# A CIN recommendation tower on one core: the diagonal blocks of the gram step loaded by DMA from a DRAM copy, and the second tile split inside slot 0

**Profiler page.** How to read it: one execution, slowest core, us unless ns; L and a number is a source line. 1 busy time by engine, 2 the same in 40 slices (tenths; PEclk the granted TensorE clock), 3 DMA queues, 4 the chain that set the end, 5 groups by cost and what they waited for, 6 DMA issues and landing times.

```text
span 736.4 us, 13028 instructions
## 1 busy us (share of the span) xinstructions
PE 681.2 (93%) x5329; PEld 285.9 (39%) x5329; DVE 494.3 (67%) x468; ACT 337.9 (46%) x604; POOL 364.3 (49%) x388
## 2 busy tenths in 40 slices
PE   1358798989999999999999999999999999999998
PEld 0112233334434443344434443344434443344356
DVE  4007387885888558487888558487888558487960
ACT  1051445455555455355555455355555455354343
POOL 6777777777777572734757372734757000000000
PEclk9997899999999999999999999999999999999999
DMA  7038264665666526465666526465666526355600
GB/s 129 7 53 184 24 132 99 125 118 112 124 123 126 106 37 130 96 120 111 121 127 121 105 39 128 94 118 114 124 116 127 109 30 123 85 116 112 117 2 1
DMA packets 56584, 73.42 MB, mean 100 GB/s; under 512 B 16741, under 2 KB 23533, under 8 KB 56509
## 3 DMA queue, kind: packets, MB, share of 16 engines
q1 hardware_dynamic: 44237, 69.42, 47.8%
q0 software_dynamic: 12288, 3.17, 3.8%
HBM read 5.43 MB, written 0.01 MB: 7 GB/s over the span
## 4 chain that ended last, share of the span: by engine, by line
PE 86%; DVE 4%; ACT 3%; POOL 3%; issue 2%; DMA 1%; SPq 1%; ACTq 0%; DVEq 0%
PE acc L576 44%; PE acc L566 11%; PE ring L552 5%; PE misc L601 5%; PE ring L559 3%; DVE prod L468 3%; PE misc L610 3%; PE ring L628 3%; POOL emb L209 3%; PE misc L591 2%; PE misc L543 2%; PE ring L619 2%; PE misc L583 1%; PE ring L620 1%; SPq L191 1%
## 5 line engine op out<-in xcount | busy, mean ns | idle before, releaser
L468 DVE TENSOR_TENSOR prod<-ring,x1w 128x1024 f32<-128x1024 f32 x384 | 443.2, 1217 | 158.9 <-PE ring L552 148.4
L209 POOL DMA_INDIRECT emb<-in_table,idx x384 | 364.1, 948 | 205.7 <-issue 113.7
L576 PE MATMUL acc<-prod,w 128*64 128x512 f32 x1536 | 369.9, 606 | 7.1 <-DVE prod L468 4.9
L246 ACT ACTIVATE squares<-ring 120x1024 f32<-120x1024 f32 x96 | 98.1, 1024 | 182.8 <-PE ring L559 182.8
L576 PEld LDWEIGHTS acc<-prod,w 128*64 128x64 f32 x1536 | 97.4, 137 | 192.9 <-issue 131.5
L566 PE MATMUL acc<-squares,w 120*64 120x512 f32 x384 | 100.1, 610 | 1.2 <-ACT squares L246 1.2
L289 ACT ACTIVATE gram<-misc 128x416 f32<-128x416 f32 x64 | 55.6, 929 | 14.7 <-PE misc L601 13.7
L237 ACT ACTIVATE x0p<-misc 48x256 fp32r<-48x256 f32 x128 | 48.4, 378 | 20.3 <-PE misc L543 19.0
L559 PE MATMUL ring<-x0p,pair_sums 48*120 48x512 f32 x192 | 40.1, 415 | 11.4 <-ACT x0p L237 6.6
L552 PEld LDWEIGHTS ring<-x0p,wide 48*128 48x128 f32 x192 | 18.0, 184 | 78.7 <-issue 72.2
L552 PE MATMUL ring<-x0p,wide 48*128 48x512 f32 x192 | 48.3, 500 | 0.0
(11 more groups left out here) (66 smaller groups left out, 299.2 us busy)
## 6 DMA issues: line engine op xcount, KB each, us to landing
x1w<-x SPq DMA_DIRECT2D x256, 256.0 KB, 5.2
emb<-in_table,idx POOLq DMA_INDIRECT x384, 2.4
wt<-in_wt SPq DMA_DIRECT2D x1, 512.0 KB, 5.6
w<-in_w SPq DMA_DIRECT2D x1, 384.0 KB, 4.2
w<-in_w SPq DMA_DIRECT2D x2, 192.0 KB, 4.9
wt1a<-in_wt SPq DMA_DIRECT2D x1, 256.0 KB, 4.7
idx<-in_ids SPq DMA_DIRECT2D x1, 180.0 KB, 3.3
wt1b<-in_wt SPq DMA_DIRECT2D x1, 128.0 KB, 4.7
```

What stands on the lines that cost most here:

```text
L209: nc.gpsimd.indirect_dma_start(out=emb[:, t % 2, f, :], out_offset=None, in_=x["tables"][f], in_offset=bass.IndirectOffsetOnAxis(ap=idx[:, ...
L246: nc.scalar.activation(squares[:, c, :], ring[b][0:ONE].rearrange("p k c -> p (k c)"), ACT.Square)\
L468: nc.vector.tensor_tensor(prod[:, (STEPS * q + s) % NZ, :], ring[n % 2].rearrange("p k c -> p (k c)"), x1w[:, q % 2, h, :], ALU.mult).then ...
L576: m = nc.tensor.matmul(acc[q % 2][H * k:H * k + H, :], w1[:, h * FGS + f, :], z[:, k * BLK:(k + 1) * BLK], start=s == 0, stop=s == STEPS - 1)
```

**Timings so far.**

| | before |
|---|---|
| median of 3 runs | 739.5 us (738.34 to 740.41) |
| profiled execution, its own time | 738.15 us |
| its span | 736.4 us |
| mean granted TensorE clock | 0.986 |
| TensorE busy | 681.2 us, 93% |
| VectorE busy | 494.3 us, 67% |
| ScalarE busy | 337.9 us, 46% |
| DMA, mean rate | 100 GB/s |
| scaled diagonal copies on ScalarE | 128 of 440 ns |

**Computes.**

```python
e = jnp.stack([tbl_f[ids[:, f]] for f in range(24)], axis=1)      # [2048, 24, 16]
Xk, outs = e, []
for W in (W0, W1, W2):                                            # 64 maps each
    Wr = W.reshape(24, Xk.shape[1], 64)
    Xk = jnp.einsum('bfd,bhd,fho->bod', e, Xk, Wr)
    outs.append(Xk.sum(axis=2))
z = jnp.concatenate(outs, axis=1)                                 # [2048, 192]
h = jnp.concatenate([z, dense_ctx], axis=1)                       # [2048, 208]
h = jnp.maximum(h @ W_top1 + b_top1, 0.0)
h = jnp.maximum(h @ W_top2 + b_top2, 0.0)
y = h @ W_top3
```

**Change tried.** The diagonal blocks are no longer computed. ScalarE turns each gathered tile to (d, f) order (`turn_emb`), SyncE stores it to DRAM (`store_emb_t`), and four DMAs a slot (`load_diag`) write the 96-byte rows of x0 into the blocks of `diag`, which was zeroed once. The samples of a tile are dealt to the halves by even and odd (`order` in `turn`), and the copies out of the gram and of the first layer's sums put them back. The second tile is turned inside slot 0, after product 7, and block 2's first and third pair sums use the buffer `pair`.

```diff
-        collect = sb("collect", [128, 2, F], F32R)
+        emb_t = sb("emb_t", [TB, 2, D, F])
+        x0_rows = bass.AP(x["x0_rows"].tensor, 0, [[D * F, B], [1, D * F]])
@@ sync
+            def store_emb_t(t):
+                sp.wait_ge(emb_t_done, t + 1)
+                sp.dma_start(x0_rows[t * TB:(t + 1) * TB, :], emb_t[:, t % 2, :, :].rearrange("p d f -> p (d f)"))\
+                  .then_inc(emb_t_stored[t % 2], 16)
+            def load_diag(q):
+                t = q // 2
+                sp.wait_ge(emb_t_stored[t % 2], stores_of(t))
+                if q < 2:
+                    sp.wait_ge(pads_zeroed, 3)
+                else:
+                    sp.wait_ge(gram_ready, q - 1)
+                rows = x0_rows[q * SB:(q + 1) * SB, :].rearrange("(c b r) (d f) -> b (r d) c f", r=2, b=CB, f=F)
+                for b in range(CB):
+                    sp.dma_start(diag[b::CB, q % 2, :, b, 1:1 + F], rows[b]).then_inc(diag_in[q % 2], 16)
             for p in range(SLOTS):
                 load_x1w(p)
+                if p == 1:
+                    store_emb_t(0)
+                    store_emb_t(1)
+                if p >= 1:
+                    load_diag(p - 1)
+                if p % 2 == 1 and 3 <= p < SLOTS - 1:
+                    store_emb_t((p + 1) // 2)
+            load_diag(LAST)
@@ scalar
-            def diagonals(q):
...
+            def turn_emb(t):
+                act.wait_ge(gathered[t % 2], gathers_of(t))
+                if t >= 2:
+                    act.wait_ge(emb_t_stored[t % 2], stores_of(t - 2))
+                nc.scalar.activation(emb_t[:, t % 2, :, :], emb[:, t % 2].rearrange("p f d -> p d f"), copy).then_inc(emb_t_done, 1)
@@ scalar, copy_gram and copy_sum1
-                    gram[:, :, first:first + SB].rearrange("p f (c r b) -> p r c b f", r=2, b=CB)[:, part],
+                    gram[:, :, first:first + SB].rearrange("p f (c b r) -> p r c b f", r=2, b=CB)[:, part],
...
+                    for r in range(2):
+                        last = nc.scalar.activation(z0[:, k, r], rows[:, r], copy)
@@ vector, in a slot
-                    if s == 7 and q + 1 < SLOTS:
+                    if s == 7 and q == 0:
+                        split_lo(1)
+                    if s == (7 if q > 0 else 11) and q + 1 < SLOTS:
                         sum_x1(q + 1)
-                    if s == 11 and q == 0:
-                        split_lo(1)
-            nc.vector.memset(collect[:, :, :].bitcast(F32), 0.0).then_inc(pads_zeroed, 1)
+            nc.vector.memset(diag[:, :, :, :, :], 0.0).then_inc(pads_zeroed, 1)
@@ tensor, turn(t)
+                order = ident.rearrange("p (c b r) -> p c r b", r=2, b=CB)
...
-                                            parts[:, 2 * j:2 * j + 2, :].rearrange("b e p -> b (e p)").bitcast(F32), ident[:, :])
+                                            parts[:, 2 * j:2 * j + 2, :].rearrange("b e p -> b (e p)").bitcast(F32), order)
@@ tensor, in a slot
-            def collect_x0t(q):
-                for g in range(G):
-                    m = nc.tensor.matmul(misc[0][:, g * 2 * F:(g + 1) * 2 * F], x0p[:, q // 2 % 2, q % 2, g * 128:(g + 1) * 128],
-                                         collect[:, :, :].rearrange("p k f -> p (k f)"), start=True, stop=True)
-                m.then_inc(x0t_ready, 1)
             def gram_of(q):
+                pe.wait_ge(diag_in[q % 2], diags_of(q))
...
-                collect_x0t(q)
                 contract(q, 2)
                 contract(q, 3)
...
                 contract(q, 7)
+                if q == 0:
+                    turn(1)
...
                 contract(q, 10)
+                if q == 0:
+                    pe.wait_ge(turn_copied, 2)
+                    add_pairs(2, 0, None)
@@ tensor, after slot 0
-                    pe.wait_ge(diag_done, 1)
-                    turn(1)
                     pe.wait_ge(multiplied, products_of(2))
-                    sums_at_once(2, 0)
+                    add_pairs(2, 1, 0)
+                    layer1(2, 0)
+                    add_pairs(2, 2, None)
+                    layer1(2, 1)
+                    layer1(2, 2)
```

More of the change, by code:

```diff
@@ L127, in tower @@
         x2_copied, x2t_ready, x2t_copied = sem("x2_copied"), sem("x2t_ready"), sem("x2t_copied")
-        x0t_ready, diag_done = sem("x0t_ready"), sem("diag_done")
+        emb_t_done = sem("emb_t_done")
+        emb_t_stored = [sem(f"emb_t_stored{i}") for i in range(2)]
+        diag_in = [sem(f"diag_in{i}") for i in range(2)]
         gram_ready, gram_copied = sem("gram_ready"), sem("gram_copied")
@@ L136, in tower, with stores_of, diags_of @@
         LAST = SLOTS - 1
+        x0_rows = bass.AP(x["x0_rows"].tensor, 0, [[D * F, B], [1, D * F]])
+        def stores_of(t):
+            return 16 * (t // 2 + 1)
+        def diags_of(q):
+            return 16 * CB * (q // 2 + 1)
         def gathers_of(t):
@@ L207, in gather @@
                     pool.wait_ge(lo_done, t - 1)
+                    pool.wait_ge(emb_t_done, t - 1)
                 for f in range(F):
@@ L245, in square @@
                     act.wait_ge(x1_ready, p)
-                nc.scalar.activation(squares[:, c, :], ring[b][0:ONE].rearrange("p k c -> p (k c)"), ACT.Square)\
+                sums = (pair if b is None else ring[b])[0:ONE]
+                nc.scalar.activation(squares[:, c, :], sums.rearrange("p k c -> p (k c)"), ACT.Square)\
                     .then_inc(squared, 1)
@@ L305, in copy_sum1 @@
                 act.wait_ge(x1_summed, 8 * nb + 8)
-                z0 = z0d[0:H, nb * 512:(nb + 1) * 512].rearrange("p (q k b) -> p k q b", k=2, b=BB)
+                z0 = z0d[0:H, nb * 512:(nb + 1) * 512].rearrange("p (q k g b r) -> p k r q g b", k=2, r=2, b=CB, q=8)
                 for k in range(2):
-                    rows = sum1[H * k:H * k + H, nb * 8 * BB:(nb + 1) * 8 * BB]
-                    last = nc.scalar.activation(z0[:, k], rows.rearrange("p (q b) -> p q b", b=BB), copy)
+                    rows = sum1[H * k:H * k + H, nb * 8 * BB:(nb + 1) * 8 * BB].rearrange("p (q g r b) -> p r q g b", r=2, b=CB, q=8)
+                    for r in range(2):
+                        last = nc.scalar.activation(z0[:, k, r], rows[:, r], copy)
                 last.then_inc(z0_copied, 1)
@@ L343, in slot @@
                     copy_x2t(q - 1)
-                diagonals(q)
                 if q == 0:
                     split_hi(1)
+                    turn_emb(1)
                 if t is not None and t <= 4:
                     split_hi(t)
+                    turn_emb(t)
                 if q >= 9 and q % 8 == 1:
@@ L384, in slot @@
                     split_hi(q // 2 + 2)
[L386 to L390, removed]
+                    turn_emb(q // 2 + 2)
             def hidden1_half(last, m):
@@ L427, in _ @@
                 copy_x1(p)
+            turn_emb(0)
             for q in range(SLOTS):
@@ L431, in _ @@
                     copy_turned(1)
-                    sums_at_once(2, 0)
+                    square(2, 0, None)
+                    square(2, 1, 0)
+                    square(2, 2, None)
+                    copy_x1(2)
             copy_sum1(NB - 1)
@@ L481, in slot @@
                         split_lo(t)
-                    if s == 7 and t is not None and t <= 4:
+                    if s == 5 and t is not None and t <= 4:
                         split_lo(t)
-                    if s == 7 and q + 1 < SLOTS:
+                    if s == 7 and q == 0:
+                        split_lo(1)
+                    if s == (7 if q > 0 else 11) and q + 1 < SLOTS:
                         sum_x1(q + 1)
-                    if s == 11 and q == 0:
-                        split_lo(1)
             nc.vector.memset(parts[:, :, 2 * F:64].bitcast(F32), 0.0).then_inc(pads_zeroed, 1)
             nc.vector.memset(mix[:, :, :], 0.0).then_inc(pads_zeroed, 1)
-            nc.vector.memset(collect[:, :, :].bitcast(F32), 0.0).then_inc(pads_zeroed, 1)
+            nc.vector.memset(diag[:, :, :, :, :], 0.0).then_inc(pads_zeroed, 1)
             for k in range(2):
@@ L512, in _ @@
                 nc.vector.tensor_copy(wide[:, f, :].rearrange("p (h f) -> p h f", f=FG),
-                                      field[:, f * FG:(f + 1) * FG].unsqueeze(1).broadcast_to([128, HG, FG]))
-            nc.vector.tensor_copy(collect[0:64, 0, :], field[0:64, 0:F])
-            nc.vector.tensor_copy(collect[64:128, 1, :], field[64:128, 0:F]).then_inc(picks_done, 1)
+                                      field[:, f * FG:(f + 1) * FG].unsqueeze(1).broadcast_to([128, HG, FG])).then_inc(picks_done, 1)
             nc.vector.tensor_reduce(own_row[:, :], ident[:, :].rearrange("p (d b) -> p b d", b=CB), AX.X, ALU.add)\
@@ L541, in turn @@
                 flat = pair.rearrange("p k c -> p (k c)")
+                order = ident.rearrange("p (c b r) -> p c r b", r=2, b=CB)
                 for j in range(D // 2):
-                    m = nc.tensor.transpose(flat[:, j * 128:(j + 1) * 128],
```

(19 more changed lines are left out.)

**Forecast.** The prediction took TensorE, busy 93% of the span, to bound the slots. From 739.5 us it took 17.4 us for the removed matmuls and 5.5 us for the first join, giving 716.6 us; it predicted 717, between 710 and 726.

**Effect.** Change in run time: -1.1%.

The changed kernel takes 732.15 us (median of four runs; 728.73 us the fastest) against 739.49 us. One of the four runs, at 988.11 us with a mean granted clock of 0.663, is in this median but not in what follows: from the other three, at 728.73, 731.67 and 732.63 us, the ratio is 0.9886, 95% interval 0.9848 to 0.9924, so 8.4 us (5.6 to 11.2) less. The forecast was 717 us, with a range of 710 to 726.

The account below looks back on a forecast made before the run.

Parts of the forecast that it names:

- the step that said that ScalarE's work lies on no path: ScalarE, each slot: loses four copies of 0.44 us, gains one turned copy a tile; neither lies on the path.
- The term for the removed matmuls: TensorE, settled slots: four matmuls returning x0 transposed cost 0.56 us a slot, 17.4 us over 31 slots.
- The term for the first join: Between slots 0 and 1: earlier turn overlaps its copy with products, 5 us; pair sums not queuing, half a microsecond.
- The way to a slower kernel: Hardware DMA queue: small packets make broadcast loads fall behind VectorE, some 765 us; chance of slower 0.06.
- the bad case: Small packets of the diagonal loads cost over 200 ns each, engines need about 23 us a slot, some 765 us.

**Why the time came out 15 us above the forecast.**

The forecast was 739.5 - 17.4 - 5.5 = 716.6 us: 0.56 us of TensorE time a slot for the removed matmuls, and 5.5 us for the second tile turned inside slot 0. It called ScalarE's new copy off the path. The kernel took 732.15 us.

**The main cause is the step that said that ScalarE's work lies on no path.** ScalarE lost four copies of 0.44 us a slot, but the new copy that turns a gathered tile, 0.84 us, was put at the end of every second slot, ahead of the copy of x2 that TensorE waits for. In slots 9, 17 and 25, where the layer sums are copied out as well, TensorE's wait grew from 0.73 to 1.67 us, and in the traced run its clock, at 2.4 GHz before, stood at 1.2 GHz for 3.4 us behind it. Each of these slots became 2.35 us longer and not 0.37 us shorter: 8.2 us in all. With that copy moved behind the copy of x2, and nothing else changed, the kernel took 724.83 us, 7.3 us of the 15.5 above the forecast; the wait was 0.93 us, the three slots took 26.7 us each, and the clock did not fall in them. Added alone to the kernel before, the copy made it 0.85% (0.60% to 1.10%) slower, 6.3 us, with a wait of 1.48 us. So about 0.75 us of the longer wait is this copy's; the other 0.20 us fits the two extra copies of the layer's sums, which the forecast had called hidden or small. What failed was to reason from how busy ScalarE is (46%), and from the sum of its work, instead of from its order.

**The clock's part.** With the same order but the diagonal loads left out, TensorE waited 1.67 us in all three slots, and the clock fell in one of them: 27.45 us without the fall and 29.14 us with it. So about 0.75 us of a slot's loss is the wait, and 1.7 us the clock. The traced run of the changed kernel had the fall three times; with the copy added alone to the kernel before, it came once in three slots. What decides whether it comes stays open, and with it whether the small packets make it more frequent. It may be a reason why the three times of the changed kernel lie from 728.73 to 732.63 us; only one of them has a trace, so this isn't shown. The Trainium skill, in "TensorE: Matmul & The Clock Gate", section "A second HAM failure mode: psum-queue depth-cycling", describes a kernel that cycles through PSUM banks and whose clock goes back and forth between its two levels because TensorE idles briefly and often between groups of matmuls. The trace agrees only in part: here too the clock fell without a long pause, but behind one wait of 1.67 us, the only one of TensorE over 0.3 us between 170 and 330 us.

**The term for the removed matmuls was mis-sized.** It was put at 31 x 0.56 = 17.4 us for four matmuls a slot, by the distance from their first weight load to the next contraction. Left out alone from the kernel before, they gave 10.7 us (9.0 to 12.4), and the traces say why: from the transposes ahead of them to the contraction it was 0.95 us; it is 0.58 us in the changed kernel and 0.59 with the matmuls alone left out, so some 0.37 us a slot. A gap of 0.17 us between the transposes and the contraction stands in the rows of the changed kernel and of this one, and takes back most of the difference to 0.56. The price of work in a pipelined list is the distance between its neighbours, with it and without it, and not the distance across the work itself.

**The term for the first join was about right, in part by luck.** The forecast was 5.5 us for turning the second tile inside slot 0. In the traced run slot 1 begins at 82.25 us instead of 88.58, 6.3 us earlier: the split behind the eighth product let the turn start at 71.59 us and its 3.1 us copy overlap the last products, as forecast. But the clock has a hand in the size, and the forecast had no term for it. In the kernel before TensorE was at 1.2 GHz from 79.7 to 86.5 us, inside the join; the changed kernel was at 2.4 GHz from 63.7 us on. Two matmuls of the pair sums, before and then after:

```profile
84.70 0.78 PE L559 MATMUL ring<-x0p,pair_sums 48*120 48x512 f32 x2
```

```profile
77.44 0.49 PE L596 MATMUL ring<-x0p,pair_sums 48*120 48x512 f32 x2
```

Three more traces have the same order in slot 0: with the copy moved, with the loads left out and with both, TensorE was at 1.2 GHz until 70 to 72 us, and slot 1 began at 83.80, 83.68 and 85.30 us, which is 4.8, 4.9 and 3.3 us earlier than before. How much of the gain is the order's and how much the clock's, no run shows.

**The way to a slower kernel did not come, and the price that it started from was an order of magnitude too high.** The prediction feared that about 1,024 small packets a slot would hold up the broadcast loads. It took 127 ns a packet, the mean of a queue whose packets are mostly large, and 200 ns for the bad case. With 120 of the 128 loads left out there were 32,640 packets fewer, and the queue's share fell from 54.9% of 730.8 us to 51.9% of 727.5 us: (401.2 - 377.6) us x 16 / 32,640 = 12 ns each, an estimate. With the turned copy out of the way, the kernel took 724.83 us with these loads and 724.82 us without them. The 765 us named for the bad case don't follow from its own numbers either: 23 us for a slot of 20.4 us is 80 us over 31 slots, and 765 us is only 48 above the sum.

**What remains.** From 716.6 to the 724.8 us of the kernel with the copy moved, 6.7 us are the mis-sized term (17.4 - 10.7). The rest is a balance of small terms. Slots 2 and 4 gained 0.96 and 0.81 us from the earlier split of their tiles, where leaving out the four matmuls alone gave nothing: some 1.8 us that stood in no sum. Slot 0 began 0.95 us later in the traced run, with a stretch at 1.2 GHz from 50.0 to 53.5 us ahead of it. The strided read in the tile's transposes is 0.08 us a tile (eight matmuls 1.17 us instead of 1.09). In slots 1, 13, 14 and 23 the third layer's last matmuls were stretched by 0.4 to 0.7 us. That also occurs with the loads left out, and in no trace of the kernel before or of its variants, so the packets aren't its cause; what is stays open.

**What to carry to other kernels.**

A new instruction on an engine that is half idle is free only if nothing that the bound engine waits for stands behind it in that engine's list: place it behind the copy that the bound engine needs next, and look in the slots where other rare work has already used up the slack. Price removed work on a pipelined engine by the distance between its neighbours with and without it. A transfer split into many small packets is priced by packets of that size, not by the queue's mean.

**What the runs showed of the hardware.**

- TensorE's clock stood at 1.2 GHz for 3.4 us behind a single wait of 1.67 us, in an engine otherwise busy from slot to slot. At the same place a wait of 0.73 or 0.93 us never had a fall behind it. Between 100 and 180 us there were waits of 1.42 us, in slots 2 and 4, with no fall either; with waits of 1.48 us in the kernel before with the copy added, the clock fell in one slot of three. The length of the wait alone doesn't settle it: 1.67 us had the fall behind it in three slots of three in the changed kernel, and in one of three with the diagonal loads left out. One such stretch costs 1.7 us.
- A packet of the 96-byte loads from DRAM took about 12 ns of a DMA engine (an estimate from the queue's share with and without them), against 127 ns for the mean packet of the kernel before, and taking out 1,088 of them a slot changed the time by nothing that could be measured.
- Matmuls of 128 x 512 that follow transposes of 128 x 128 begin 0.17 us after the last transposes' weight load ended; with the four 128 x 48 matmuls between, there is no such gap in the rows.
